# VectorE reads the layers' inputs from SBUF, without ScalarE's copies to PSUM

**Profiler page.** How to read it: one execution, slowest core, us unless ns; L and a number is a source line. 1 busy time by engine, 2 the same in 40 slices (tenths; PEclk the granted TensorE clock), 3 DMA queues, 4 the chain that set the end, 5 groups by cost and what they waited for, 6 DMA issues and landing times.

```text
span 1204.9 us, 16279 instructions
## 1 busy us (share of the span) xinstructions
PE 1137.0 (94%) x6344; PEld 550.2 (46%) x6344; DVE 1095.2 (91%) x551; ACT 274.5 (23%) x465; POOL 975.8 (81%) x691
## 2 busy tenths in 40 slices
PE   0389999999999999999999999999999999999998
PEld 0123345354553635455363544536354453635444
DVE  0499999999999999999999999999999999999893
ACT  0112222222222222222222231222222222222211
POOL 6778888888888888888888888888888888883450
PEclk9899999999999999999999999999999999999999
DMA  3887665677655577765667765566776556677130
GB/s 101 254 279 263 184 196 193 205 235 240 199 169 178 192 226 239 227 191 172 187 196 230 240 217 172 183 185 215 232 240 198 172 173 200 223 237 235 37 70 1
DMA packets 108077, 234.55 MB, mean 195 GB/s; under 512 B 20224, under 2 KB 37904, under 8 KB 108000
## 3 DMA queue, kind: packets, MB, share of 16 engines
q1 hardware_dynamic: 54720, 162.14, 38.2%
q10 hardware_dynamic: 36896, 67.13, 20.1%
q0 software_dynamic: 16384, 4.23, 3.4%
HBM read 157.92 MB, written 8.40 MB: 138 GB/s over the span
## 4 chain that ended last, share of the span: by engine, by line
PE 79%; DVE 11%; issue 4%; POOL 2%; DMA 2%; SPq 0%; ACT 0%; ACTq 0%; DVEq 0%; POOLq 0%
PE acc L541 70%; DVE zv L375 10%; PE top_ps L623 3%; POOL emb L302 2%; PE top_ps L613 1%; PE top_ps L615 1%; PE top_ps L605 1%; PE top_ps L592 1%; DVE x0t L386 1%; PE top_ps L630 1%; PE acc L565 1%; DMA rot<-x_rows 1%; DMA x_rep<-x_sb 0%; DMA x_rows<-x0t 0%; SPq L240 0%
## 5 line engine op out<-in xcount | busy, mean ns | idle before, releaser
L375 DVE TENSOR_TENSOR zv<-x_ps,rot 128x2048 f32<-128x2048 f32 (+1 forms) x516 | 1077.3, 2147 | 64.5 <-PE acc L541 39.1
L541 PE MATMUL acc<-zv,w_sb 128*64 128x512 f32 x3356 | 779.4, 597 | 23.0 <-DVE zv L375 20.9
L302 POOL DMA_INDIRECT emb<-tables,idx x512 | 487.6, 952 | 142.4 <-issue 132.5
L541 PEld LDWEIGHTS acc<-zv,w_sb 128*64 128x64 f32 x3356 | 309.5, 137 | 395.6 <-issue 256.7
L316 POOL TENSOR_TENSOR zp<-rot,x_rep 128x1024 f32<-128x1024 f32 x125 | 428.9, 3432 | 37.5 <-DMA x_rep<-x_sb 24.9
L425 ACT ACTIVATE x_ps<-x_rep 128x1024 f32<-128x1024 f32 x128 | 132.1, 1032 | 435.6 <-DVE zv L375 352.2
L541 PE MATMUL acc<-zp,w_sb 128*64 128x512 f32 x740 | 186.8, 592 | 0.0
L541 PE MATMUL acc<-zv,w 128*64 128x256 f32 x1024 | 119.4, 386 | 13.6 <-DVE zv L375 13.6
L452 ACT ACTIVATE x_sb<-acc 128x256 f32<-128x256 f32 (+1 forms) x128 | 59.3, 489 | 250.7 <-PE acc L541 250.4
L541 PEld LDWEIGHTS acc<-zp,w_sb 128*64 128x64 f32 x740 | 68.6, 137 | 90.2 <-issue 68.5
L541 PEld LDWEIGHTS acc<-zv,w 128*64 128x64 f32 x1024 | 71.2, 138 | 60.0 <-DVE zv L375 16.0
(11 more groups left out here) (30 smaller groups left out, 162.9 us busy)
## 6 DMA issues: line engine op xcount, KB each, us to landing
rot<-x_rows SPq DMA_DIRECT2D x256, 512.0 KB, 6.7
x_rep<-x_sb ACTq DMA_DIRECT2D x256, 256.0 KB
quad<-x_rows SPq DMA_DIRECT2D x32, 512.0 KB, 5.7
emb<-tables,idx POOLq DMA_INDIRECT x512
x_rows<-x0t SPq DMA_DIRECT2D x128, 64.0 KB
w_sb<-w SPq DMA_DIRECT2D x2, 512.0 KB
wt<-w_top SPq DMA_DIRECT2D x1, 512.0 KB
wt<-w_top SPq DMA_DIRECT2D x1, 256.0 KB
```

The lines of the kernel that those rows point to most:

```text
L302: nc.gpsimd.indirect_dma_start(emb[s % EMBS][:, i, :], None, tables, bass.IndirectOffsetOnAxis(ap=idx[:, s, i:i + 1], axis=0)).then_inc(ga ...
L375: nc.vector.tensor_tensor(out=zv[:, n % RING, 0:tiles, :], in0=bass.AP(x_ps[unit % 2], 0, [[STEP, P], [0, tiles], [1, STEP]]), in1=rot[s % ...
L541: ins = nc.tensor.matmul(acc[bank][HID * ab:HID * ab + HID, 0:width], weights, z[:, ab * BANK + n * width:ab * BANK + (n + 1) * width], st ...
```

**Starting point.**

| | before |
|---|---|
| median of 3 runs | 1208.12 us (1207.61 to 1208.92) |
| the profiled execution's time | 1206.73 us |
| its span | 1204.9 us |
| TensorE busy | 1137.0 us (94%) |
| VectorE busy | 1095.2 us (91%) |
| ScalarE busy | 274.5 us (23%) |
| GpSimd busy | 975.8 us (81%) |
| chain that ended last | TensorE 79%, VectorE 11%, issue 4%, GpSimd 2%, DMA 2% |

**Computes.**

```python
# B, M, D = 2048, 32, 16; three layers of 64
e = jnp.stack([tbl_0[ids[:, 0]], ..., tbl_31[ids[:, 31]]], axis=1)
x0 = xk = e
for W in (W0, W1, W2):
    xk = jax.nn.relu(jnp.einsum('bmd,bhd,mhk->bkd', x0, xk, W))
    outs.append(jnp.sum(xk, axis=2))
h = jnp.concatenate([jnp.concatenate(outs, axis=1), dense_ctx], axis=1)
h = jnp.maximum(h @ W_top1 + b_top1, 0.0)
h = jnp.maximum(h @ W_top2 + b_top2, 0.0)
y = h @ W_top3
```

**Modification.** VectorE's product takes its first input from `quad` or `x_rep` in SBUF and waits for the transfer that fills it. ScalarE's `fill`, the buffers `x_ps` and their semaphore are gone. The transfers that refill `quad` and `x_rep` now wait until VectorE's last product of the unit that read them is done, where they waited for ScalarE's copy.

```diff
-        x_ps = [pb("x_ps0", [P, STEP]), pb("x_ps1", [P, STEP])]
...
             def load_quad(s):
                 sp.wait_ge(scratch_written[s % X0TS], rows_written(s))
                 if s > 0:
-                    sp.wait_ge(x_ps_ready, UNIT[0, s - 1, 0] + 1)
+                    sp.wait_ge(zv_ready, vec_done(0, s - 1))
...
             def product(layer, s, g, i):
                 n = VEC[layer, s, g] + i
-                unit = UNIT[layer, s, g]
                 first, tiles = vec_ops(layer, s, g)[i]
-                if i == 0:
-                    dve.wait_ge(x_ps_ready, unit + 1)
+                if i == 0 and layer == 0:
+                    dve.wait_ge(quad_in, 16 * (s + 1))
+                elif i == 0:
+                    dve.wait_ge(x_rep_in[layer - 1][g], 32 * (s + 1))
+                rows = (bass.AP(quad, 0, [[STEP, P], [0, tiles], [1, STEP]]) if layer == 0 else
+                        bass.AP(x_rep[layer - 1], g * STEP, [[HALVES * STEP, P], [0, tiles], [1, STEP]]))
...
                 nc.vector.tensor_tensor(out=zv[:, n % RING, 0:tiles, :],
-                                        in0=bass.AP(x_ps[unit % 2], 0, [[STEP, P], [0, tiles], [1, STEP]]),
+                                        in0=rows,
                                         in1=rot[s % SETS][:, first:first + tiles, :], op=ALU.mult
                                         ).then_inc(zv_ready, 1)
...
-            def fill(unit):
-
-                layer, s, g = UNITS[unit]
-                if unit >= 2:
-                    act.wait_ge(zv_ready, VEC[UNITS[unit - 2]] + len(vec_ops(*UNITS[unit - 2])))
-                if layer == 0:
-                    act.wait_ge(quad_in, 16 * (s + 1))
-                    src = quad[:, :]
-                else:
-                    act.wait_ge(x_rep_in[layer - 1][g], 32 * (s + 1))
-                    src = x_rep[layer - 1][:, g, :]
-                nc.scalar.activation(x_ps[unit % 2][:, :], src, ACT.Copy).then_inc(x_ps_ready, 1)
...
             def load_x_rep(layer, s, g):
...
-                    act.wait_ge(x_ps_ready, UNIT[layer, s - 1, g] + 1)
+                    act.wait_ge(zv_ready, VEC[layer, s - 1, g] + len(vec_ops(layer, s - 1, g)))
...
-            fill(0)
...
-                if n + 1 < len(UNITS):
-                    fill(n + 1)
```

More of the change, by code:

```diff
@@ L210, in build @@
         x_rep_in = [[sem(f"x{n + 1}_rep{g}_in") for g in range(HALVES)] for n in range(2)]
-        x_ps_ready = sem("x_ps_ready")
         zv_ready, zp_ready = sem("zv_ready"), sem("zp_ready")
```

**Forecast.** TensorE (94% busy) and VectorE (91%) were taken to bound the kernel together. 1204.9 us plus GpSimd's 489.5 less 39.1 gave about 1655; some GpSimd work meeting VectorE's idle time made it 1600 us, range 1430 to 1680.

**Effect.** Slower: a run takes 52.7% more time than it did.

The changed kernel takes 1844.97 us (1844.47 to 1846.53, four runs) against 1208.52 us before (1208.12 us above, here with a fourth run): 1.527 times as long, interval 1.524 to 1.530, or 636 us more. The range forecast was 1430 to 1680 us.

A forecast was written before the change was run, and what follows sets the result against it.

The forecast's parts named there:

- Direction: Whole kernel: slower by over 0.2% with chance 0.92, within 0.2% with 0.03, faster by over 0.2% with 0.05.
- Taking ScalarE's copies away: ScalarE's copies, 132.1 and 32.9 us, go; only 5.0 us of VectorE's idle time goes back to one, gain at most about 5 us.
- GpSimd's products and additions exclude VectorE's: SBUF reads: VectorE's 1077.3 us and GpSimd's 489.5 us follow one another, nearly in full in the likeliest case.
- the 39.1 us that VectorE waited for TensorE: VectorE's waits for TensorE: 39.1 us, subtracted from the span plus GpSimd's work.
- The step that failed: GpSimd's SBUF reads: only products, 274.1 and 154.9 us, and additions, 60.5 us, were counted; gathers were not in the sum.
- Full exclusion: VectorE and GpSimd: all 489.5 us of GpSimd's products and additions exclusive with VectorE's work, span about 1655 us.
- The rival that the engines do not disturb each other: VectorE and GpSimd read SBUF undisturbed, the copies' waits and 5.0 us go: about 1203 us; no separate chance named.

**Why the prediction was wrong.**

**The main cause.** With both inputs in SBUF, VectorE's products no longer run beside the GpSimd instructions that read SBUF. This loses time in two ways. VectorE's products and GpSimd's products and additions are done one after the other: with 464 of the 512 gathers left out, the changed kernel took 1630 us, 422 us more than the 1208 us before. And an indirect gather issued while a VectorE product runs waits for its end. The gathers took 1878 ns on average instead of 952 ns, which made GpSimd the engine that sets the time (62% of the chain, from 2%): they bring another 215 us, to 1845 us. Leaving them out of the kernel before changed nothing (1207.7 us).

**Direction, right.** The forecast was slower, with a chance of 0.92. The later refills of the inputs, made alone with the operand still in PSUM, took 1210.2 us, so nearly all of the loss goes with the operand in SBUF. With all products given to VectorE the kernel with SBUF operands took 1418 us, 427 us less than the changed kernel, although VectorE computes more: most of the loss needs GpSimd's products beside VectorE's.

**Taking ScalarE's copies away was held worth at most 5 us: not contradicted.** ScalarE went from 274.5 to 113.4 us busy, and it was on 0% of the chain before and after. In the changed kernel any such gain is buried.

**GpSimd's products and additions exclude VectorE's: right, and near in size, in part by luck.** The prediction put VectorE's 1077 us and GpSimd's 489.5 us one after the other, which gives 1655 us less some GpSimd work in VectorE's idle time, so 1600 us. Without most gathers the measured time was 1630 us, and VectorE's busy time grew by 414 us of the possible 489.5. Another term was wrong the other way: the 39.1 us that VectorE waited for TensorE were taken off the sum as if they would vanish, and in this run they were 43.1 us. In one pair of the trace GpSimd's product took its usual 2.37 us and VectorE's 4.79 us. The Trainium skill, "SBUF — State Buffer", section "Who interferes with whom", says that a VectorE instruction with two SBUF inputs contends with a GpSimd instruction that reads SBUF. The trace agrees, with the 4.79 us of this pair against 2.28 us undisturbed.

**The step that failed: only products and additions were taken to read SBUF.** The sum left out GpSimd's largest group, 512 gathers with 487.6 us of busy time before. A gather reads its row numbers from SBUF. The prediction put its lengthening at nothing, without a reason, and its mean doubled: 474 of the 620 us by which GpSimd's busy time grew. With plain transfers of the same size in place of the gathers, all 512 took 534 to 699 ns, median 534, and the kernel took 1613 us. The Trainium skill, "SBUF — State Buffer", section "Who interferes with whom", infers that making the transfers' descriptors needs only the write side, which a product of this kind leaves free. The 534 ns of the plain transfers agree. That an indirect gather waits because it also reads from SBUF fits its 1878 ns, but it was not tested apart from other differences between the two instructions.

**Why the upper bound did not hold: GpSimd's own queue was not priced.** "Full exclusion", 1655 us, is a sum over VectorE alone. GpSimd was 81% busy before, with another 132.5 us of issue between its gathers, so it had 1204.9 - 975.8 - 132.5 = 97 us left, part of them waits that nothing can fill. The longer gathers alone ask for 474 us. So the limit moved to GpSimd, and the other engines wait behind it: TensorE 361 us for GpSimd's products, and VectorE 305 us for the buffers that TensorE frees.

**The rival that the engines do not disturb each other, out.** By it the kernel would have taken about 1203 us, and it took 1845. The part of that idea that holds is smaller: the SBUF operand does not make a product slower by itself. With all products on VectorE its median was 2279 ns from SBUF and 2285 ns from PSUM.

**Left open.** TensorE's granted clock was lower, 0.869 on average instead of 0.996, and this may be part of the 1845 us. TensorE's busy time rose from 1137.0 to 1325.0 us; how much of these 188 us lengthened the kernel was not measured apart. Whatever it is, the 422 and the 215 us contain it.

**What to carry to other kernels.**

Before an operand of VectorE moves from PSUM to SBUF, list everything that GpSimd reads from SBUF at the same time, the row numbers of its gathers too, and price two sums: VectorE's work plus GpSimd's reads, and GpSimd's own queue with each read lengthened by the wait for a VectorE instruction. Here the second was the larger, and it set the time. A copy into PSUM that ScalarE makes off the chain (165 us of it here) can be what keeps two other engines apart; and where the operand must be in SBUF, giving GpSimd less to compute can be faster: with all products on VectorE the SBUF version took 1418 us instead of 1845. With the operand in PSUM the same step was a loss, from 1208 us to 1350 us, so whether GpSimd's help pays hung on where VectorE's operand was.

**What the runs showed of the hardware that was not expected.**

- An indirect gather on GpSimd that is issued during a VectorE product with two SBUF inputs waits for the product's end. Beside an unbroken run of products one gather passes per product: 2.20 us from start to start instead of 1.25. It does not hold the product up (2.28 us beside gathers). A plain transfer of the same size on the same queue does not wait (534 ns, median of 512).
- TensorE's clock fell with its feed. Its mean granted value fell from 0.996 before to 0.869, and was 0.989 in the version with all products on VectorE, where TensorE was busy for 86% of the span instead of 72%. The changed kernel's timeline has eight matmuls of the same size after a short and after a long idle time, and the table of windows gives the clock (PEclk) before, in and after the idle time:

```profile
904.61 1.94 PE L526 MATMUL acc<-zv,w_sb 128*64 128x512 f32 x8 [0.17 <-DVE zv L376]
...
912.24 3.60 PE L526 MATMUL acc<-zp,w_sb 128*64 128x512 f32 x8 [5.69 <-POOL zp L314]
```
```profile
core 0: us, PE busy (x) PEld busy (x) DVE busy (x) ACT busy (x) POOL busy (x), PEclk, DMA share, GB/s
902.40:906.60 4.20, 3.88 (x16) 1.06 (x16) 4.20 (x2) 0.70 (x3) 4.18 (x3) 1.00 0.73 143
907.00:912.00 5.00, 0.00 (x0) 0.00 (x0) 5.00 (x2) 0.00 (x0) 5.00 (x1) 0.68 0.58 200
912.20:915.90 3.70, 3.66 (x11) 1.23 (x12) 3.70 (x2) 0.00 (x0) 3.26 (x2) 0.54 0.10 18
916.00:920.00 4.00, 4.00 (x25) 2.76 (x25) 2.06 (x2) 0.27 (x1) 3.39 (x3) 1.00 0.99 356
```

  After TensorE had stood idle for 5.69 us its clock was granted at 0.54 on average, near its lower level of 1.2 GHz (0.5 of 2.4 GHz), and eight matmuls took 3.60 us instead of 1.94. In the stretch from 916 us on, with TensorE busy all the time, it was at 1.00 again.
